# Order of the products with A and of chunk 5 in a three-layer interaction network

**Profile.** One profiled execution on the slowest core, in us unless ns is written; L12 is line 12 of the kernel. 1 busy time (PEld: TensorE's weight loads), 2 busy tenths in 40 slices (PEclk: granted clock), 3 DMA queues, 4 the chain that ended last, 5 costly groups with the idle time before them and its releaser, 6 DMA issues.

```text
span 89.2 us, 1024 instructions
## 1 busy us (share of the span) xinstructions
PE 69.3 (78%) x333; PEld 50.4 (56%) x333; DVE 47.6 (53%) x43; ACT 32.8 (37%) x46; POOL 46.5 (52%) x45
## 2 busy tenths in 40 slices
PE   0062069999928999999419779999999999999921
PEld 0050057778603388775216468888888888886800
DVE  0035995996720519910999998899030033033471
ACT  6505684606056398940259446145203000000000
POOL 5816729994019405999404999900894041551400
PEclk9999999999999999999995799999999999999996
DMA  1799999999999999343140039000000000000000
GB/s 54 238 326 353 375 359 354 262 184 185 190 322 409 403 410 321 88 134 97 38 139 1 0 59 397 26 0 0 4 0 0 0 0 0 0 0 0 0 0 0
DMA packets 7223, 12.77 MB, mean 143 GB/s; under 512 B 787, under 2 KB 3667, under 8 KB 6963
## 3 DMA queue, kind: packets, MB, share of 16 engines
q1 hardware_dynamic: 6787, 11.93, 41.8%
q10 hardware_dynamic: 432, 0.79, 4.9%
HBM read 10.88 MB, written 1.05 MB: 134 GB/s over the span
## 4 chain that ended last, share of the span: by engine, by line
PE 41%; DMA 28%; DVE 7%; SPq 6%; POOL 5%; ACT 5%; issue 5%; DVEq 0%; POOLq 0%
PE a_ps L538 25%; DMA w_sb<-w 17%; PE x_ps L538 7%; DMA x<-x 5%; DMA a_by_fields<-at_sb 4%; POOL feat L266 4%; PE a_ps L607 3%; DVE r_in L441 3%; DMA f<-a_by_fields 3%; ACT at_sb L335 2%; ACT feat L335 2%; PE a_ps L585 2%; PE a_ps L584 2%; SPq L235 2%; POOL x L296 1%
## 5 line engine op out<-in xcount | busy, mean ns | idle before, releaser
L266 POOL TENSOR_TENSOR feat<-r_in,feat 128x1024 fp32r<-128x1024 f32 x8 | 20.4, 2549 | 9.8 <-ACT feat L335 9.4
L538 PE MATMUL x_ps<-feat,w_hi 128*128 128x512 f32 x64 | 21.2, 436 | 4.4 <-POOL feat L266 2.5
L538 PEld LDWEIGHTS x_ps<-feat,w_hi 128*128 128x128 f32 x64 | 12.6, 206 | 9.2 <-POOL feat L266 3.8
L532 PE MATMUL z_ps<-xs,pick 128*128 128x512 f32 x24 | 9.5, 493 | 9.8 <-DVE xs L474 5.3
L259 POOL TENSOR_TENSOR xs<-x_in,xs 32x512 fp32r<-32x512 f32 x7 | 10.1, 1454 | 12.1 <-ACT xs L335 11.9
L538 PE MATMUL a_ps<-feat,a_hi 128*128 128x512 f32 x64 | 16.2, 395 | 0.0
L468 DVE SCALAR_TENSOR_TENSOR x<-a_ps,vec,x 128x512 f32<-128x512 f32 x8 | 6.0, 751 | 17.4 <-PE a_ps L585 16.9
L538 PEld LDWEIGHTS a_ps<-feat,a_hi 128*128 128x128 f32 x64 | 12.0, 188 | 2.8
L273 POOL TENSOR_TENSOR x<-x 128x512 f32<-128x512 f32 x6 | 7.7, 1292 | 10.6 <-DVE x L468 10.5
L532 PEld LDWEIGHTS z_ps<-xs,pick 128*128 128x128 f32 x24 | 5.2, 234 | 11.8 <-issue 5.7
L448 DVE TENSOR_TENSOR feat<-z_ps,feat 128x1024 fp32r<-128x1024 f32 x8 | 9.7, 1217 | 3.1 <-ACT feat L335 3.0
(11 more groups left out here) (62 smaller groups left out, 56.8 us busy)
## 6 DMA issues: line engine op xcount, KB each, us to landing
w_sb<-w SPq DMA_DIRECT2D x8, 512.0 KB, 12.6
x_in<-xl SPq DMA_DIRECT2D x8, 256.0 KB, 6.6
r_in<-xr SPq DMA_DIRECT2D x2, 1024.0 KB, 10.2
w_sb<-w SPq DMA_DIRECT2D x1, 768.0 KB, 6.2
a_by_fields<-at_sb SPq DMA_DIRECT2D x4, 192.0 KB, 3.8
x<-x SPq DMA_DIRECT2D x2, 256.0 KB, 3.7
zz<-z_hi ACTq DMA_DIRECT2D x2, 256.0 KB, 9.3
x<-x SPq DMA_DIRECT2D x1, 512.0 KB, 16.5
```

The costliest lines, as they stand in the source:

```text
L266: nc.gpsimd.tensor_tensor(feat[:, c, 1, of_half(1), :], z_of(c, 1), feat[:, c, 0, of_half(1), :].bitcast(f32), ALU.subtract).then_inc(lo_d ...
L532: last = nc.tensor.matmul(field_bank(c, half)[:, k, :], pick[:, half * PER_HALF + k, :], xs[:, c, :], start=True, stop=True)
L538: nc.tensor.matmul(bank, weights[:, k, :], feat[:, c, part, k, :], start=(start and k == 0), stop=False)
```

**Timings so far.**

- time, median of 2 runs: 92.52 us (91.45 to 93.58)
- the profiled execution's own time: 91.28 us
- its span in the trace: 89.2 us
- TensorE matmuls busy: 69.3 us (78%)
- VectorE / ScalarE / GpSimd busy: 47.6 / 32.8 / 46.5 us
- mean granted clock of TensorE: 0.972
- TensorE's share of the chain that ended last: 41%
- waits for DMA in that chain: 28%

**Task.**

```python
X0 = inputs.reshape(64, 32, 64)            # batch, fields, embedding
Xi = X0
pools = []
for W, b in ((W1, b1), (W2, b2), (W3, b3)):    # 128 outputs each
    Wr = W.reshape(128, 32, Xi.shape[1])
    Xi = jnp.einsum('bhd,bmd,ohm->bod', X0, Xi, Wr) + b[None, :, None]
    pools.append(Xi.sum(axis=-1))
y = jnp.concatenate(pools, axis=-1) @ fc_W.T + fc_b
```

**Modification.** On TensorE, A of chunks 0 and 1 comes ahead of x1 of chunk 5, and A of chunks 2 and 3 each come one place earlier. On VectorE the sum of the rest of A and the low part of its main tiles come ahead of both products of chunk 5, the low part of the rest comes ahead of chunk 5's low part, and the product of chunk 1 comes ahead of chunk 7. On ScalarE the second copy of chunk 5 and the copy of the rest of A come ahead of the copy of q and of x1 of chunk 4.

```diff
@@ ScalarE
             act.wait_ge(f_sum, 1)
             copy(a_hi[:, 0:TILES, :], f1[:, 0:TILES, :]).then_inc(a_hi_done, 1)
             hi(5, 0)
+            hi(5, 1)
+            act.wait_ge(f_sum, 2)
+            copy(a_hi[0:TERMS, TILES:, :], f1[0:TERMS, TILES:, :]).then_inc(a_hi_done, 1)
             act.wait_ge(q_ready, 1)
             copy(q_sb[:, :], q_ps).then_inc(q_saved, 1)
-            hi(5, 1)
             save_x1(4)
-            act.wait_ge(f_sum, 2)
-            copy(a_hi[0:TERMS, TILES:, :], f1[0:TERMS, TILES:, :]).then_inc(a_hi_done, 1)
             split_x(6)
             split_x(7)
             hi(6, 0)
@@ VectorE
             chunk(4)
             dve.wait_ge(f_main_in, F_MAIN)
             nc.vector.tensor_tensor(f1[:, 0:TILES, :], f1[:, 0:TILES, :], f2[:, 0:TILES, :], ALU.add).then_inc(f_sum, 1)
-            mult(5, 0)
-            dve.wait_ge(a_hi_done, 1)
-            main_lo(f1, a_hi, a_lo, a_lo_done)
-            mult(5, 1)
-            lo(5)
             dve.wait_ge(f_rest_in, F_REST)
             nc.vector.tensor_tensor(f1[0:TERMS, EVEN:LIN, :], f1[0:TERMS, EVEN:LIN, :], f2[0:TERMS, EVEN:, :],
                                     ALU.add).then_inc(f_sum, 1)
-            mult(6, 0)
+            dve.wait_ge(f_sum, 1)
+            dve.wait_ge(a_hi_done, 1)
+            main_lo(f1, a_hi, a_lo, a_lo_done)
+            mult(5, 0)
+            mult(5, 1)
             dve.wait_ge(f_sum, 2)
             dve.wait_ge(a_hi_done, 2)
             rest_lo(f1, a_hi, a_lo_done)
+            lo(5)
+            mult(6, 0)
             mult(6, 1)
             lo(6)
             product(0)
+            product(1)
             mult(7, 0)
-            product(1)
             mult(7, 1)
             lo(7)
@@ TensorE
             x1_product(4)
-            x1_product(5)
             a_product(0)
             a_product(1)
+            x1_product(5)
+            a_product(2)
             x1_product(6)
-            a_product(2)
+            a_product(3)
             x1_product(7)
-            for c in range(3, CHUNKS - 1):
+            for c in range(4, CHUNKS - 1):
                 a_product(c)
```

**Forecast.** TensorE was taken to bound the kernel, never waiting again from 51.75 us before its last product. A 0.75 us later point plus 1.9 us of slow matmuls gave 2.6 us later; forecast 94.8 us, range 92.4 to 96.6 us.

**After the run.** The kernel now needs 3.6% more time.

The changed kernel takes 94.89 us (median of 11 runs, 94.64 to 96.48), the kernel before 92.24 us (median of 10 runs). The ratio is 1.0363, with a 95% interval of 1.0313 to 1.0414: slower. (Ratios here compare undisturbed runs of both kernels, medians take all of them; so the two can differ by about one per cent.) The profiled execution's span went from 89.2 to 92.8 us, 3.6 us more.

What follows compares the result with a forecast made beforehand.

Steps and rivals of the forecast that it cites:

- A shift of TensorE's restart moves the end one for one: TensorE from 51.75 us on: it never waits again before the last product, so any delay there reaches the end in full.
- The chain to the low part of the rest: From the last load's landing at 45.7 us through VectorE and ScalarE work to line 462's end near 53.2 us.
- That the rest's low part will stand behind GpSimd's subtraction of chunk 5: Line 462 on VectorE again lasts until GpSimd, needing 2.4 us undisturbed, has ended; it ends near 53.2 us.
- The sum of the places: TensorE from 53.2 us: 0.46, 3.23 and 3.0 us of products end at 59.9 us instead of 59.15, losing 0.75 us.
- The clock: TensorE behind the longer hole: about eight matmuls take 0.495 us each, twice the usual, costing 1.9 us more.
- The way in which it might have ended on the other side: Line 462 precedes GpSimd (51.3 us), clock stays up: 58.0 us, 1.1 us earlier, kernel 91.4 us; no separate chance given.

**Why the prediction was right.**

The kernel became slower by 3.6% (interval 3.1 to 4.1%), 94.89 us against 92.24 us; 94.8 us was forecast. **The main cause: A of chunk 0, now first on TensorE, ends with two matmuls that need the low part of A's rest, and VectorE makes that only at 52.9 us. TensorE stood for 3.69 us, and its clock was lowered behind this wait, which cost another 3.05 us of slow matmuls.** With the rest of A made ahead of chunk 5 on ScalarE and VectorE, and TensorE's new order kept, the wait was gone, the products were done at 56.2 instead of 62.8 us, and the ratio to the kernel before went from 1.036 to 0.981 (0.974 to 0.989; by the medians 91.6 against 92.21 us).

**"A shift of TensorE's restart moves the end one for one": held.** The three products that change places were done at 59.15 us before and 62.79 us after, 3.64 us; the span grew by 3.6 us.

**The chain to the low part of the rest: held to 0.3 us.** The prediction counted the load's landing at 45.7 us, two short operations, both products of chunk 5, ScalarE's second copy and the copy of the rest, and came to 53.2 us. The trace has the sum of the rest at 45.64 us and the end of the low part at 52.92 us; TensorE went on at 53.07 us. The prediction had TensorE stand for about 5 us, from 48 us on; it stood for 3.69 us, since A of chunk 0 itself ran at a lowered clock (0.69 from 44 to 48 us) and its first twelve matmuls ended at 49.38 us. That did not move the restart.

**That the rest's low part will stand behind GpSimd's subtraction of chunk 5: held.** It took 2.39 us and ended 0.41 us after GpSimd's subtraction, as far behind it as in the kernel before. (In the forecast, GpSimd's 2.4 us from 50.3 us on make 52.7 us; the 0.5 us from there to 53.2 us are not named.) With GpSimd made to wait for it instead, it took 0.55 us. The Trainium skill's page "SBUF — State Buffer", section "SBUF: two separate sides", says that a VectorE instruction with two inputs in SBUF and a GpSimd instruction that reads SBUF share a pair of ports as an exclusive lock, held for whole instructions. This case's traces agree: 2.39 us when GpSimd had begun first, 0.55 us when it had not. How much of the end hangs on these 1.84 us stays open: with GpSimd made to wait, the ratio of 1.025 (1.013 to 1.038) overlaps the change's, and in that trace the rest of A was summed 2.23 us later than in the changed kernel.

**The sum of the places: nearly right.** At the full clock TensorE had 0.46 + 3.23 + 2.98 = 6.67 us left from 53.07 us, to 59.74 us; that is 0.6 us later than the 59.15 us of the kernel before, and 0.75 us was forecast.

**The clock: the mechanism right, the size too small.** The prediction took 1.9 us, from about eight matmuls at half speed behind a wait of 1.9 us in the kernel before. Behind the wait of 3.69 us the last two matmuls of A of chunk 0 and the 14 of A of chunk 1 took 6.74 us in place of 3.69 us (0.46 + 3.23): 3.05 us, with the first 14 of these 16 slow. That this hangs on the idle wait was shown by filling it with 22 thrown-away matmuls: the granted clock stayed at 1.00, the 16 took 3.89 us, and the ratio fell to 1.016 (1.004 to 1.028) although TensorE did more. It doesn't need a lowered clock ahead of the wait: with TensorE's new order alone that was 1.00 from 44 to 48 us, and behind a wait of 4.52 us it was 0.50 from 52 to 56 us. The Trainium skill's page "TensorE: Matmul & The Clock Gate", Part 1, says that the engine's clock is halved by default and released by recent activity; the rows agree (0.54 and 0.60 behind the open wait, 1.00 behind the filled one).

So the forecast loss of 2.6 us was short of the traces' 3.6 us: the clock cost 1.15 us more than forecast, the sum of the places 0.16 us less. That the 94.8 us came within 0.1 us of the measured time is luck. On the 92.52 us known then, a loss of 2.6 us gives 95.1 us, and the prediction does not say why it forecast 94.8 us; the runs of the kernel before scatter from 91.01 to 94.04 us, and the medians differ by 2.65 us where the traces differ by 3.6 us.

**The way in which it might have ended on the other side** (the low part slips in ahead of GpSimd and the clock stays up) needed both, and neither came: GpSimd began at 50.16 us and the low part at 50.53 us, and the granted clock was 0.54 from 52 to 56 us.

**Which part of the change did it.** With TensorE's new order alone, on the old VectorE and ScalarE, TensorE waited even longer for the same operation (4.52 us) and the ratio was 1.022 (1.007 to 1.038). The new order on VectorE and ScalarE was to feed it, but it ended the rest's low part 0.9 us later than before: VectorE now stands for 1.59 us until the rest has come, at 45.64 us, and starts chunk 5's products at 46.59 instead of 43.93 us, and the low part of the rest still stands behind both products and both copies of chunk 5, as it had been before.

**What to carry to other kernels.**

When a product is moved ahead into idle time, follow its last operand, not its first: here 12 of 14 matmuls could run at once, and the two at the end held the engine. Price a wait on TensorE at its length plus the slow matmuls behind it (here 3.69 and 3.05 us), where nothing hides them. The kernel before also ran at a lowered clock (0.74 from 48 to 52 us), but there TensorE still had to wait 1.13 us for GpSimd, until 51.75 us, so by its trace the slowness cost nothing:

```profile
48.00:52.00 4.00, 2.87 (x8) 1.98 (x8) 3.97 (x4) 1.99 (x4) 3.76 (x2) 0.74 0.00 0
```

**What the hardware showed unexpectedly.**

The granted clock doesn't follow from the waits next to it alone. In the changed kernel TensorE started A of chunk 0 at 44.77 us after idle times of 1.38 and 0.23 us, and the clock in the stretch from 44 to 48 us was 0.69; with TensorE's new order alone it started at 44.66 us after idle times of 1.37 and 0.25 us, and the clock there was 1.00:

```profile
44.00:48.00 4.00, 3.40 (x14) 2.17 (x12) 4.00 (x5) 2.85 (x5) 0.00 (x0) 1.00 0.26 79
```

What makes the difference is not shown.

The rest of A, loaded by the same five DMAs, came between 45.6 and 47.9 us in the five traces where VectorE was waiting for it; that scatter of 2.2 us is as large as the effects looked for, so durations inside a trace say more here than the times of four runs. It is not the loads themselves that scatter: the last of the five was issued between 43.19 and 45.28 us, and the sum began 2.4 to 2.6 us after that in each of the five traces.
